# The first pair's four query halves in the score banks, and a projection in two parts

**Trace summary.** How to read it: one execution, slowest core, us unless ns; L and a number is a source line. 1 busy time by engine, 2 the same in 40 slices (tenths; PEclk the granted TensorE clock), 3 DMA queues, 4 the chain that set the end, 5 groups by cost and what they waited for, 6 DMA issues and landing times.

```text
span 470.9 us, 7463 instructions
## 1 busy us (share of the span) xinstructions
PE 428.7 (91%) x2412; PEld 322.7 (69%) x2412; DVE 316.0 (67%) x603; ACT 229.3 (49%) x478; POOL 213.2 (45%) x183
## 2 busy tenths in 40 slices
PE   7999999969499799999898999989978399999997
PEld 6788886358376576676675766757746277788885
DVE  3999994521467867669578776796776714259886
ACT  4410115554555867777678676786763402313000
POOL 2130023664655768677487677766840035202000
PEclk9799999986989999999999999999999889999999
DMA  8906021000014666767776777777767973000011
GB/s 268 428 20 167 1 71 43 1 1 0 1 37 109 155 164 160 167 158 168 166 169 164 166 169 166 168 166 166 167 158 219 241 168 92 0 2 0 24 35 33
DMA packets 24592, 56.06 MB, mean 119 GB/s; under 512 B 7536, under 2 KB 10104, under 8 KB 24184
## 3 DMA queue, kind: packets, MB, share of 16 engines
q1 hardware_dynamic: 24568, 55.76, 46.0%
HBM read 13.79 MB, written 1.05 MB: 32 GB/s over the span
## 4 chain that ended last, share of the span: by engine, by line
PE 52%; SPq 23%; DVE 11%; ACT 5%; issue 4%; POOL 2%; DMA 2%; ACTq 0%; DVEq 0%; POOLq 0%
SPq L391 23%; PE C L1087 7%; PE S L1146 6%; PE S L810 5%; PE S L812 5%; PE S L811 5%; DVE x L1257 3%; PE S L1049 3%; PE S L1056 2%; PE S L1057 2%; PE S L1058 2%; ACT room L700 2%; PE S L908 2%; PE S L933 1%; PE M L1016 1%
## 5 line engine op out<-in xcount | busy, mean ns | idle before, releaser
L700 ACT ACTIVATE room<-S,negmax 128x256 f32<-128x256 f32 (+7 forms) x128 | 94.4, 740 | 79.5 <-DVE negmax L1410 63.0
L1410 DVE TENSOR_REDUCE negmax<-S 128x1 f32<-128x640 f32 (+3 forms) x64 | 64.8, 1013 | 61.7 <-PE S L1061 61.6
L1400 DVE STREAM_TRANSPOSE room<-room 128x768 f32<-128x768 f32 (+4 forms) x96 | 92.4, 964 | 0.0
L1087 PE MATMUL C<-room,values 128*64 128x256 f32 (+3 forms) x608 | 69.0, 378 | 12.6 <-DMA room<-room 12.5
L485 POOL TENSOR_TENSOR turned<-qT,cos_room 64x512 f32<-64x512 f32 x32 | 40.9, 1279 | 63.1 <-ACT swapped L662 63.0
L1257 DVE SCALAR_TENSOR_TENSOR x<-S,wts,x 128x256 f32<-128x256 f32 x128 | 61.9, 483 | 8.0 <-PE S L812 4.0
L1087 PEld LDWEIGHTS C<-room,values 128*64 128x64 f32 x608 | 41.1, 138 | 37.6 <-DMA room<-room 12.5
L810 PE MATMUL S<-whi,xhi 128*128 128x512 f32 x128 | 52.5, 410 | 0.6 <-DVE x L1257 0.5
L811 PE MATMUL S<-wlo,xhi 128*128 128x512 f32 x128 | 51.3, 401 | 0.0
L812 PE MATMUL S<-whi,xlo 128*128 128x512 f32 x128 | 51.1, 400 | 0.0
L1056 PE MATMUL S<-k_hi,q_hi 128*128 128x512 f32 (+3 forms) x128 | 48.8, 381 | 0.1
(11 more groups left out here) (175 smaller groups left out, 753.0 us busy)
## 6 DMA issues: line engine op xcount, KB each, us to landing
room<-room SPq DMA_DIRECT2D x384, 104.0 KB, 2.2
wq_room<-in_expert_w SPq DMA_DIRECT2D x8, 512.0 KB, 6.6
room<-in_W_qc SPq DMA_DIRECT2D x1, 2048.0 KB, 12.3
room<-in_W_o SPq DMA_DIRECT2D x1, 2048.0 KB, 17.9
x<-in_x SPq DMA_DIRECT2D x4, 256.0 KB, 4.1
wq_room<-in_W_qr SPq DMA_DIRECT2D x1, 1024.0 KB, 5.8
ctxT<-in_W_idx SPq DMA_DIRECT2D x1, 1024.0 KB, 4.8
out<-x SPq DMA_DIRECT2D x3, 256.0 KB, 2.1
```

Of the source, the lines that this page charges most:

```text
L700: act.activation(slots(stage[j])[:, :, h, at:at + w, :].rearrange("p a k n -> p k a n"), S[u % 3][:, from_col:from_col + w * P].rearrange( ...
L1087: mm = pe.matmul(cols[64 * h:64 * h + 64, t0:t0 + (count - 1) * out_step + 1:out_step, :], values[:, kt, :], blocks.rearrange("p a t n -> ...
L1400: dve.transpose(out=blocks, in_=blocks).then_inc(staged, 1)
L1410: dve.tensor_reduce(negmax[:, u % 3, h:h + 1], S[u % 3][:, 0:w], AX.X, ALU.max, negate=True).then_inc(negmax_ready, 1)
```

**Old kernel.**

| | us |
|---|---|
| median of 3 runs | 473.71 (472.55 to 476.35) |
| the profiled execution, its time | 472.65 |
| its span | 470.9 |
| busy TensorE / VectorE / ScalarE / GpSimd | 428.7 / 316.0 / 229.3 / 213.2 |

**Reference program.**

```python
c, cp = x @ W_c, x @ W_cp
q = concat([q_c, rope(q_r)]);  k = concat([k_c, rope(k_r)])      # 16 heads, rope over 64 columns
scores = einsum('bhqd,bhkd->bhqk', q, k) * scale                 # causal
probs = softmax(scores)
attn = einsum('bhqk,bhkd->bhqd', probs, v)
# sparse part: top 8 rows by gate for each of 8 index heads, small attention, mean -> io
out = (attn + io).transpose(...).reshape(b, s, NH * D_V) @ W_o
x = x + out
x = x + 0.5 * ffn(layernorm(x))
```

**Modification.** The first pair's four query halves are made one after the other in the four banks YB (the score banks S0 and S1) ahead of the loop. GpSimd rotates the two halves of head 0, VectorE those of head 1, with rooms of their own for the second halves. The copy of the gathered rows on VectorE comes after these rotations, and the next pair's query weights are split at unit 0 of the first pair as in all others. The first units wait bank by bank. After the last pair the projection is made in two parts, two tiles to a bank: "early" over seven pairs, "late" over the last, each added to x by VectorE. Two early ones stand ahead of the last pair's first value product.

```diff
-HIGH_AT = {0: {2: 0, 3: 1}, 1: {1: 0, 2: 1}}
-WEIGHTS_AT = {0: 2, 1: 0}
+HIGH_AT = {1: 0, 2: 1}
+WEIGHTS_AT = 0
...
+    + [("own", h, half) for half in range(2) for h in range(2)]
-Y_TAIL = [("project", t) for t in range(NT)] \
+Y_TAIL = [(name, i) for name in ("early", "late") for i in range(4)] \
...
 # GpSimd
-            for h in range(2):
-                query_rotate(2 + h, h, 0, 2 + h)
+            for half in range(2):
+                use = yr.use(("own", 0, half))
+                pool.wait_ge(use[2], use[3] + 1)
+                rotate(qT[KV:P, 0, BANK * half:BANK * (half + 1)], half, 2 + half, own_parts[0] if half else swapped[:, 0, :])
...
-                if first:
-                    for h in range(2):
-                        query_rotate(rotation(0, h, 1), h, 1, len(M_ORDER) + h)
-                else:
+                if not first:
                     spread(2 * g - 1, 1)
-                    if not last:
-                        low_query_weights(g + 1)
+                if not last:
+                    low_query_weights(g + 1)
...
-                if first:
-                    low_query_weights(1)
...
 # ScalarE
-            query_copy(2, 0, 0, 2)
+            for half in range(2):
+                for h in range(2):
+                    copy_swapped(yr.use(("own", h, half)), qT[:, h, BANK * half:BANK * (half + 1)],
+                                 None if half else h + 1, own_parts[h] if half else swapped[:, h, :])
+                if half == 0:
+                    act.wait_ge(roped, 2)
+                    act.copy(k_hi[:, :], keysT[:, :]).then_inc(khi_ready, 1)
             drain(t_use(("values",)), values[:, :, :], lambda b: b[:, :].rearrange("p (t n) -> p t n", t=NT),
                   scale=1.0 / SCALE)
-            query_copy(3, 1, 0, 3)
-            act.copy(k_hi[:, :], keysT[:, :]).then_inc(khi_ready, 1)
...
 # TensorE
-            query(0, 0, 2)
+            own_query(0, 0)
+            own_query(1, 0)
             turn_values()
+            query_latent_wait(1)
+            own_query(0, 1)
+            own_query(1, 1)
             sel_rows(0)
-            query(1, 0, 3)
             sel_rows(1)
-            query_latent_wait(1)
...
-                    if first and u in OWN_AT:
-                        query(OWN_AT[u], 1, len(M_ORDER) + OWN_AT[u])
...
+            def project(name, i, pairs):
+
+                use = y_use((name, i))
                 bank = begin(use)
+                for n in range(2):
+                    t = 2 * i + n
+                    for g in pairs:
+                        mm = pe.matmul(bank[:, n * O:(n + 1) * O], ctxT[:, g, t * P:(t + 1) * P], absV[:, g, :],
+                                       start=(g == pairs[0]), stop=(g == pairs[-1]))
                 mm.then_inc(use[1], 1)
+            def project_early(i):
+                if i % 2 == 0:
+                    pe.wait_ge(probs_ready, EXPS * (PAIRS - 1) + exps_until(UNITS - 3 + i // 2))
+                pe.wait_ge(c_free, c_group(PAIRS - 2, i // 2) + 1)
+                project("early", i, range(PAIRS - 1))
+            def project_last(i):
+                pe.wait_ge(c_free, c_group(PAIRS - 1, i // 2) + 1)
+                project("late", i, (PAIRS - 1,))
+
+            project_early(0)
+            project_early(1)
+            sums_turn(2 * PAIRS - 1, m_count(PAIRS - 1, ("last", 1)))
             weigh(PAIRS - 1, 1, 0)
-            pe.wait_ge(probs_ready, EXPS * PAIRS)
-            project(0)
-            project(1)
-            sums_turn(2 * PAIRS - 1, m_count(PAIRS - 1, ("last", 1)))
-            project(2)
-            project(3)
+            project_early(2)
+            project_last(0)
+            project_last(1)
+            project_early(3)
             weigh(PAIRS - 1, 1, 1)
             weigh(PAIRS - 1, 1, 2)
 
+            pe.wait_ge(probs_ready, EXPS * PAIRS)
             xnT_turn(2, 0)
-            for t in range(GT, NT):
-                project(t)
+            project_last(2)
+            project_last(3)
...
 # VectorE
-            take("rows", rowsT, lambda b: b[:, 0:KD * SEL].rearrange("p (k s) -> p k s", k=KD))
-
+            def own_rotate(half):
+
+                use = yr.use(("own", 1, half))
+                dve.wait_ge(use[2], use[3] + 1)
+                cols = slice(BANK * half, BANK * (half + 1))
+                dst = qT[KV:P, 1, cols]
+                parts = own_parts[1][KV:P, :] if half else swapped[KV:P, 1, :]
+                dve.tensor_tensor(own_turned, dst, cosT[:, cols], ALU.mult).then_inc(own_step, 1)
+                dve.tensor_tensor(parts, parts, sinT[:, cols], ALU.mult).then_inc(own_step, 1)
+                dve.wait_ge(own_step, 2 * half + 2)
+                dve.tensor_tensor(dst, own_turned, parts, ALU.add).then_inc(own_roped, 1)
+                dve.wait_ge(own_roped, half + 1)
+
+            dve.wait_ge(rope_in, 32)
+            own_rotate(0)
             dve.wait_ge(khi_ready, 1)
             dve.tensor_tensor(k_lo[:, :], keysT[:, :], k_hi[:, :].bitcast(F32), ALU.subtract).then_inc(klo_ready, 1)
+            own_rotate(1)
+            take("rows", rowsT, lambda b: b[:, 0:KD * SEL].rearrange("p (k s) -> p k s", k=KD))
...
+            group_sums(1, EXPS * PAIRS)
+            residual("early", 0)
+            residual("early", 1)
             context(PAIRS - 1, 0, m_count(PAIRS - 1, ("sums", 0)))
-            group_sums(1, EXPS * PAIRS)
-            for t in range(GT):
-                residual(t)
+            residual("late", 0)
+            residual("late", 1)
+            residual("early", 2)
             norm_stats(2, 0)
             norm_apply(2, 0)
+            residual("early", 3)
             context(PAIRS - 1, 1, m_count(PAIRS - 1, ("last", 1)))
-            for t in range(GT, NT):
-                residual(t)
+            residual("late", 2)
+            residual("late", 3)
```

More of the change, by code:

```diff
@@ L80 @@
 INDEX_AT = {"selected": 0, "sqkv": 1, "sscores": 2, "smean": 4, "sout": 5, "io": 6, "io_row": 7, "io_all": 8}
-OWN_AT = {0: 0, 1: 1}
 NEXT_AT = {3: (0, 0), 5: (1, 0), 7: (0, 1), 9: (1, 1)}
-HIGH_AT = {0: {2: 0, 3: 1}, 1: {1: 0, 2: 1}}
-WEIGHTS_AT = {0: 2, 1: 0}
+HIGH_AT = {1: 0, 2: 1}
+WEIGHTS_AT = 0
 EDGE_AT = 8
@@ L95 @@
     + [("latent_kv", 0), ("index_gate", 1), ("latent_kv", 1)] \
-    + [("latent_q", m, half) for half in range(2) for m in range(2)]
-Y_TAIL = [("project", t) for t in range(NT)] \
+    + [("latent_q", m, half) for half in range(2) for m in range(2)] \
+    + [("own", h, half) for half in range(2) for h in range(2)]
+Y_TAIL = [(name, i) for name in ("early", "late") for i in range(4)] \
     + [("y", 1, t, c) for t in range(NT) for c in range(CHUNKS)]
@@ L104 @@
 T_ORDER = ffn_turns(0, 0) + [("xnT", 1, i) for i in range(4)] + [("values",)]
-M_ORDER = [("gate", 0, 0), ("gate", 0, 1)] + [("query", h) for h in range(2)]
-M_OWN = 2
+M_ORDER = [("gate", 0, 0), ("gate", 0, 1)]
 M_TURN = [("sums", 1), ("query", 0, 0), ("query", 1, 0), ("query", 0, 1), ("sums", 0), ("query", 1, 1)]
 def m_count(g, key):
-    first = len(M_ORDER) + M_OWN
+    first = len(M_ORDER)
     if isinstance(g, int) and g == 0:
@@ L234, in build @@
         wqcT = room[:, 4096:2 * 4096].rearrange("p (h n) -> p h n", h=NH)
+        own_parts = [room[:, 6656 + BANK * h:7168 + BANK * h] for h in range(2)]
+        own_turned = room[KV:P, 7680:8192]
         ws3 = ctxT[:, :, :].rearrange("p g n -> p (g n)")[:, 6400:6912].rearrange("p (w n) -> p w n", w=4)
@@ L290, in build @@
         cphi_ready, wshi_ready, wslo_ready, roped = sem("cphi_ready"), sem("wshi_ready"), sem("wslo_ready"), sem("roped")
+        own_roped, own_step = sem("own_roped"), sem("own_step")
         scores_ready, negmax_ready, probs_ready = sem("scores_ready"), sem("negmax_ready"), sem("probs_ready")
@@ L325, in rotation @@
         def rotation(g, h, half):
-            return 2 + 4 * g + 2 * half + h
+            return 4 * g + 2 * half + h
         def c_group(g, group):
@@ L479, in _, with rotate @@
             pool.wait_ge(wosum_ready, 1)
-            def rotate(dst, half, n, slot):
+            def rotate(dst, half, n, swapped_parts):
                 cols = slice(BANK * half, BANK * (half + 1))
-                parts = swapped[KV:P, slot, :]
+                parts = swapped_parts[KV:P, :]
                 pool.tensor_tensor(turned, dst, cosT[:, cols], ALU.mult).then_inc(pool_step, 1)
@@ L503, in _ @@
                 pool.wait_ge(use[2], use[3] + 1)
-                rotate(keysT[KV:P, BANK * i:BANK * (i + 1)], i, i, i)
+                rotate(keysT[KV:P, BANK * i:BANK * (i + 1)], i, i, swapped[:, i, :])
             def query_rotate(n, h, half, prior):
                 pool.wait_ge(m_free, prior + 1)
-                rotate(qT[KV:P, h, BANK * half:BANK * (half + 1)], half, n, h)
+                rotate(qT[KV:P, h, BANK * half:BANK * (half + 1)], half, n, swapped[:, h, :])
             def spread(n, group):
@@ L650, in _, with copy_swapped @@
                 xnT_drain(1, i)
```

(100 more changed lines are left out.)

**Estimate beforehand.** The prediction took two TensorE waits, either side of a middle paced by the SyncE queue, as what the change touches. From 473.7 us it took 11 for the head and 8.5 for the tail: 454.2 us, range 449 to 461.

**After the run.**

| | before | after |
|---|---|---|
| median us | 473.4 (472.55 to 476.35) | 459.17 (458.06 to 460.86) |
| the profiled execution, its time | 472.65 | 460.86 |
| its span | 470.9 | 459.1 |
| busy TensorE / VectorE | 428.7 / 316.0 | 428.7 / 327.2 |

A forecast was written before the change was run, and what follows sets the result against it.

The forecast's parts named there:

- The tail as idle time filled: Last pair: two early projection tile pairs fill TensorE's 7.8 us idle before the first value product; with the slow product, 8.5 us.
- The last of the three batches of copies: SyncE queue: third batch waits for the value product, ending near 385 instead of 380; queue busy until 383 anyway.
- The worst case of 479 us: Third batch 8 us late, last products waiting, head costing VectorE and ScalarE TensorE's saving: 479 us; over 1% slower given 0.02.
- The first scores earlier by 2.6 us: First pair: four banks and half the rotations on VectorE leave TensorE only its own work, ending near 104, not 106.6.
- TensorE's wait of 6.3 us for the next pair's query weights: First pair, at 128.3 us: making the next pair's low weights ahead of q_lo removes this wait, 6.3 us.
- The gathered rows waited for some 2 us: First pair: state products (3.7 us) wait some 2 us for the rows, their copy moving behind VectorE's rotations; counted against.
- The forecast of 11 us for the head: First pair: the head's sum, 2.6 + 2.5 + 2.0 + 6.3 - 2, about 11 us gained.
- two query halves that no longer stand between the scores: First pair: second-half queries no longer stand between the score units, 2.5 and 2.0 us at the low clock.
- An earlier start moves the whole middle: Between head and tail: SyncE queue issues 48 copies a pair in about 30.6 us; an earlier first batch moves everything earlier.

**Why the prediction was right, and where its size was off.**

The change made the kernel faster, 459.17 us against 473.4 us, where 454.2 us (449 to 461) was forecast. The main cause of the gain is the tail: the part of the projection that needs no data of the last pair fills TensorE's wait for the last pair's first transposed probabilities. With the new tail alone the kernel took 463.06 us against 474.75 us beside it, and with the same products put back behind the first value product the changed kernel took 468.2 us. The head, the first pair's four query halves made ahead of the loop, gave much less than forecast. That the total still fell within the range is partly luck: the tail gave 2 us more than forecast, and without them the time would have been 461.2 us, just past the range's end.

- **The tail as idle time filled: right, and a little undersized.** Forecast was 8.5 us: 7.8 us of idle time and about 1 us of a slow value product (these two add up to 8.8). From the last pair's first copy to the second FFN it went from 56.5 to 46.0 us, so 10.5 us. Idle time before the value product (7.77 us) is gone. That product went from 4.09 us, at a granted clock of 0.52 in 376 to 380 us, to 2.37 us at 1.00: 1.7 us and not 1, since the same product took 2.37 us in an earlier pair of the kernel before, too. And TensorE's idle 0.86 us ahead of turning the normalised rows, not counted in the forecast, went too: 10.3 us together.
- **The last of the three batches of copies: right that it does no harm.** It waits for the first value product, which was forecast to end near 385 us and ended at 382.2; the batch starts at 382.3 us, and the last value products at 396.15 us still come without a wait. The worst case of 479 us, though, does not follow from what it names: a head worth nothing and 8 us lost against the tail's 8.5 us give about 473 us.
- **The first scores earlier by 2.6 us: nearly right**, 104.33 instead of 106.61 us, 2.3 us. TensorE's wait of 6.3 us for the next pair's query weights is gone, also as forecast.
- **The gathered rows waited for some 2 us: this is the step that failed.** The term of the head's sum for the state products' wait (32 products of 8 columns, which need a copy of the gathered rows) was mis-sized: it measured 5.2 us, and the products themselves then took 6.99 us instead of 3.7 us. The forecast of 11 us for the head came out as 3.6 us at the queue's first copy. The wait is so long because the rows' copy stands behind both of VectorE's rotations and k_lo (the low part of the keys, one operation on 128x1024), and these took 10.5 us (99.44 to 109.93). An estimate at the durations without stretching, three operations of 0.69 us and the copy of 0.29 us behind ScalarE's last input of the second rotation at 104.05 us, puts the copy's end at 106.4 us; TensorE was free at 105.1 us, so the wait would have been 1.3 us, near the 2 us forecast. No term of the forecast has the operations stretching beside GpSimd's, and that is what the trace shows. The last operation of the rotation took 0.69 us with GpSimd idle and 1.73 us with GpSimd at work, and k_lo took 2.18 us. In the kernel before, k_lo took only 1.40 us although GpSimd was at work; there GpSimd's operation beside it stretched, to 2.25 us instead of 1.3. The Trainium skill, in "SBUF — State Buffer", section "Who interferes with whom", says that a VectorE instruction with two SBUF inputs contends with a GpSimd instruction that reads SBUF; these durations agree. With the rows' copy moved ahead of k_lo and the second rotation, and nothing else, the kernel took 452.4 us, the queue started at 127.80 us, 9.9 us ahead of the kernel before, and the head was worth nearly its forecast of 11 us.
- **The clock: not in the forecast's sum, and as large as the wait's miss.** The forecast took the state products at 3.7 us; they took 3.3 us more. The granted clock was 0.50 (1.2 GHz) from 109 to 125 us, so the products behind them, up to the next pair's first query, took 9.2 us, against about 6.5 us in the kernel before without the query half that stood between them there. The head's sum closes with these: 2.3 us at the first scores, 4.5 us of two query halves that no longer stand between the scores and 6.3 us of the wait for the next pair's weights, less 5.2, 3.3 and 2.7 us, is 1.9 us, and that query comes 2.0 us earlier. The obvious reading, that the wait of 5.2 us caused the low clock, is not enough: with that wait gone the clock was 0.50 in 105 to 110 us all the same, with TensorE busy 5.00 of 5.00 us, and the products took 6.94 us. With the 64-column row products put ahead of ten 512-column query products instead of behind them, the state products took 3.69 us, and the clock fell right behind them, at 108.5 us, after more than 10 us in which TensorE had not waited. So the low clock here came behind small products even without idle time; each order was traced in one execution. The Trainium skill, in "TensorE: Matmul & The Clock Gate", section "What's actually happening", calls 1.2 GHz the default that activity releases. The fall during the wait in the changed kernel, at 108.2 us, agrees with that; the falls behind small products came while the profile showed TensorE as fully busy.
- **An earlier start moves the whole middle: right in kind, uneven in size.** The queue issues one copy each 0.64 us, 30.6 us for a pair's 48, as the forecast had it. Of the 3.6 us at the first copy 1.25 us were left at the last pair in the changed kernel's trace; in the kernel with the head alone 3.4 of 4.2 us were left. The difference lies in single copies that come 1.3 to 2.2 us behind the one before instead of 0.64 us, at other places in each execution (the 336 copies took 221.7 us before, 224.1 us after, 222.6 us with the head alone). What delays them was not tried and stays open.

**What to carry to other kernels.**

When an engine gets new work to shorten one wait, look at what stands behind that work in its order: here a copy of 0.29 us, put behind 10 us of rotations, held TensorE for 5.2 us and cost 6.8 us of the kernel. Price elementwise work that is split between VectorE and GpSimd by rows in which both are busy. Splitting four rotations with that copy behind them took 459.17 us and leaving all to GpSimd 454.82 us, but splitting them with the copy moved ahead took 452.4 us, so here it was the order that cost, and these runs do not show that the split did. An idle stretch at the end of a loop is filled with the part of a sum that needs no late data, and its value is the idle time plus what the clock loses in it.

**What the runs showed of the hardware.**

- TensorE's granted clock fell from 1.00 to 0.50 at 108.5 us while TensorE had been busy without a wait since 98.06 us, right behind 3.69 us of 8-column products. With 3.68 us of 64-column products and 0.85 us of idle time just ahead of the 8-column ones, the clock was 0.50 already during these, and they took 6.94 us; with ten 512-column products just ahead they ran at 1.00 and took 3.69 us.
- Two-input VectorE operations (64x512) took 0.69 us with GpSimd idle and 1.21 to 1.76 us beside GpSimd's; GpSimd's own took 1.27 us and up to 2.12 us beside VectorE's (2.25 us in the kernel before). Counted from GpSimd's first operation, two rotations side by side were done after 6.5 us (97.65 to 104.18), and two in a row on GpSimd, one operation stretched beside k_lo, after 8.7 us (96.93 to 105.58).
